# Windowed attention and a 3x3 convolution: the attention's output projection from one float32 product to three float16 products, with the halves made on GpSimd

## The diff under test

The output projection's weights are kept as two float16 matrices, the rounded value and the remainder, in place of one in float32. ScalarE's copy of `ps_o` goes to a ring of two groups in float32. GpSimd gets two more instructions in each turn, between the normalising product and the subtraction of the maximum: it makes the float16 high half of the group of turn `n-5` and then the low half, both into buffers that hold two units. TensorE's float32 product becomes three float16 products, high by high, low by high and high by low, summed in the same PSUM bank, and it waits for the low half in place of ScalarE's copy.

```diff
-        wo = sb("wo", C, F32)
+        wo_h, wo_l = sb("wo_h", C, F16), sb("wo_l", C, F16)
...
-                    dve.tensor_copy(wo[:], rawn[:, SPANS[1][0]:SPANS[1][1]])
+                    dve.tensor_copy(wo_h[:], rawn[:, SPANS[1][0]:SPANS[1][1]]).then_inc(w_qh, 1)
                     dve.tensor_copy(wq_h[:], rawn[:, 0:3 * C]).then_inc(w_qh, 1)
-                    dve.wait_ge(w_qh, 1)
+                    dve.wait_ge(w_qh, 2)
+                    dve.tensor_tensor(wo_l[:], rawn[:, SPANS[1][0]:SPANS[1][1]], wo_h[:], ALU.subtract)
...
-            of = sb("of", 2 * 1024, F32, pb)
+            of = sb("of", 2 * 256, F32, pb)
+            oh, ol = sb("oh", 2 * 1024, F16, pb), sb("ol", 2 * 1024, F16, pb)
...
                             if g == 0:
-                                pe.wait_ge(sem["of_done"], (u - 1) * GROUPS)
+                                pe.wait_ge(sem["ol_done"], (u - 1) * GROUPS)
                             need(pe, sem["x1_done"], n - 2 * GROUPS)
                             returned_ps_y(u, g)
                             ob = slot % 2
-                            pe.matmul(ps_y[:, 0:QP], wo[:], of[:, ob * 1024 + g * QP:ob * 1024 + (g + 1) * QP],
-                                      start=True, stop=True).then_inc(sem["y_mm"], 1)
+                            o_at = slice(ob * 1024 + g * QP, ob * 1024 + (g + 1) * QP)
+                            pe.matmul(ps_y[:, 0:QP], wo_h[:], oh[:, o_at], start=True, stop=False)
+                            pe.matmul(ps_y[:, 0:QP], wo_l[:], oh[:, o_at], start=False, stop=False)
+                            pe.matmul(ps_y[:, 0:QP], wo_h[:], ol[:, o_at], start=False, stop=True
+                                      ).then_inc(sem["y_mm"], 1)
...
                             act.wait_ge(sem["o_mm"], n - 3)
-                            need(act, sem["y_mm"], (u - 2) * PAR)
-                            act.copy(view(of, 0, 128, ((slot - 1) % 2) * 1024 + g * GW * QN,
-                                          [[QP, PAR], [1, GW * QN]]),
-                                     view(ps_o, 0, 128, 0, [[GW * QN, PAR], [1, GW * QN]])
-                                     ).then_inc(sem["of_done"], 1)
+                            need(act, sem["ol_done"], n - 5)
+                            act.copy(of[:, b0 * 256:(b0 + 1) * 256], ps_o[:, 0:256]).then_inc(sem["of_done"], 1)
...
+                        if on(n - 5, GT):
+                            v, vg, vslot = (u - 1, g - 1, slot - 1) if g else (u - 2, GROUPS - 1, slot - 2)
+                            pool.wait_ge(sem["of_done"], n - 4)
+                            need(pool, sem["y_mm"], (v - 1) * PAR)
+                            at = (vslot % 2) * 1024 + vg * GW * QN
+                            dims, src = [[QP, PAR], [1, GW * QN]], view(of, 0, 128, b1 * 256, [[GW * QN, PAR], [1, GW * QN]])
+                            pool.tensor_copy(view(oh, 0, 128, at, dims), src).then_inc(sem["oh_done"], 1)
+                            pool.wait_ge(sem["oh_done"], n - 4)
+                            pool.tensor_tensor(view(ol, 0, 128, at, dims), src, view(oh, 0, 128, at, dims), ALU.subtract
+                                               ).then_inc(sem["ol_done"], 1)
```

More of the change, by code:

```diff
@@ L391, in conv_preact_program @@
                      "b_done", "e_done", "s2_done", "max_done", "sub_done", "exp_done", "sum_done", "rcp_done",
-                     "norm_done", "t_mm", "pt0_done", "pt1_done", "v_mm", "vf_done", "o_mm", "of_done", "y_mm",
+                     "norm_done", "t_mm", "pt0_done", "pt1_done", "v_mm", "vf_done", "o_mm", "of_done", "oh_done", "ol_done", "y_mm",
                      "x1_done", "x1_read", "x1_stored", "zeroed", "st_used", "edges", "tiles_done", "turned", "flags_done", "all_tiles")
```

## What the kernel has to compute

```python
x = x + attention(group_norm(x), W_qkv, W_out, rel_height, rel_width)
x = x + conv3x3(group_norm(x) * tile_mask, weight) + bias

def attention(x, ...):            # 8x8 query windows, 12x12 key windows, 4 heads of 32
    q, k, v = split(einsum('bchw,oc->bohw', x, W_qkv))
    s = einsum('bnd,bmd->bnm', q * SCALE, k) + rel_pos_emb(q * SCALE) + FIXED_MASK
    out = einsum('bnm,bmd->bnd', softmax(s), v)
    return einsum('bchw,oc->bohw', out, W_out)      # the output projection
```

## Baseline

| | before |
|---|---|
| time, median of 3 runs (lowest to highest) | 3497.68 us (3497.41 to 3499.49) |
| the profiled execution: its own time, its span | 3496.82 us, 3495.0 us |
| TensorE matmuls, busy | 3273.6 us (94%) |
| VectorE, busy | 3267.8 us (93%) |
| ScalarE, busy | 2818.6 us (81%) |
| GpSimd, busy | 2168.9 us (62%) |
| output projection on TensorE, 1024 instructions | 332.5 us |
| GpSimd idle before the subtraction of the maximum, waiting for VectorE | 461.6 us |
| GpSimd idle before the normalising product, waiting for VectorE | 312.4 us |

### Profiler output for the unedited kernel

One profiled execution on the slowest core, in us unless ns is written; L12 is line 12 of the kernel. 1 busy time (PEld: TensorE's weight loads), 2 busy tenths in 40 slices (PEclk: granted clock), 3 DMA queues, 4 the chain that ended last, 5 costly groups with the idle time before them and its releaser, 6 DMA issues. The chain is left out here.

```text
span 3495.0 us, 134713 instructions
## 1 busy us (share of the span) xinstructions
PE 3273.6 (94%) x55822; PEld 2222.8 (64%) x55822; DVE 3267.8 (93%) x6167; ACT 2818.6 (81%) x4951; POOL 2168.9 (62%) x2815
## 2 busy tenths in 40 slices
PE   0699999999999999899999999999699999999999
PEld 0477777777777777677777777777244444444444
DVE  9799999999999999999999999999799888888887
ACT  0688888988888889799999999997667767777674
POOL 1466666666666666566666666665556665656654
PEclk9999999999999999999999999999799999999999
DMA  9334443344433433333333333332433333443332
GB/s 402 105 109 124 124 120 114 114 124 124 122 115 111 118 90 92 81 91 92 91 91 93 94 94 94 94 94 81 163 136 150 149 151 149 161 151 148 152 149 85
DMA packets 433694, 431.51 MB, mean 123 GB/s; under 512 B 10176, under 2 KB 406336, under 8 KB 414656
## 3 DMA queue, kind: packets, MB, share of 16 engines
q1 hardware_dynamic: 433088, 422.91, 37.5%
HBM read 288.39 MB, written 134.48 MB: 121 GB/s over the span
## 5 line engine op out<-in xcount | busy, mean ns | idle before, releaser
L1119 POOL TENSOR_TENSOR sb_tf<-sb_cf 128x1024 f32<-128x1024 f32 x256 | 610.4, 2385 | 415.9 <-DVE sb_tl L1100 387.0
L593 PEld LDWEIGHTS ps_s<-sb_kf,sb_qb 128*64 128x64 f32 x16384 | 523.9, 138 | 190.5 <-issue 98.8
L737 DVE TENSOR_TENSOR sb_qb<-ps_q,sb_own_head 128x1024 f32<-128x1024 f32 x512 | 621.1, 1213 | 12.1 <-PE ps_q L530 11.7
L893 POOL TENSOR_TENSOR sb_scores<-sb_scores,sb_smax 128x288 f32<-128x288 f32 x512 | 343.6, 671 | 461.6 <-DVE sb_smax L716 461.6
L593 PE MATMUL ps_s<-sb_kf,sb_qb 128*64 128x54 f32 x16384 | 592.7, 225 | 19.5 <-issue 12.7
L1005 PE MATMUL ps_c<-sb_th,sb_wc_h 128*128 128x512 f16 x1536 | 586.4, 382 | 23.7 <-DVE sb_tl L1100 23.6
L1005 PE MATMUL ps_c<-sb_tl,sb_wc_h 128*128 128x512 f16 x1536 | 585.4, 381 | 0.0
L1005 PE MATMUL ps_c<-sb_th,sb_wc_l 128*128 128x512 f16 x1536 | 585.4, 381 | 0.0
L887 POOL TENSOR_TENSOR sb_d<-sb_scores,sb_srcp 128x288 f32<-128x288 f32 x512 | 343.5, 671 | 312.9 <-DVE sb_srcp L686 312.4
L1034 ACT CAST sb_th<-sb_tf 128x1024 f16<-128x1024 f32 x256 | 263.9, 1043 | 274.9 <-POOL sb_tf L1119 273.8
L1100 DVE TENSOR_TENSOR sb_tl<-sb_tf,sb_th 128x1024 f16<-128x1024 f32 x256 | 426.8, 1667 | 17.2 <-ACT sb_th L1034 17.1
(11 more groups left out here) (131 smaller groups left out, 7219.1 us busy)
## 6 DMA issues: line engine op xcount, KB each, us to landing
sb_xc<-x SPq DMA_DIRECT2D x64, 1280.0 KB, 5.4
sb_x<-rows SPq DMA_DIRECT2D x128, 512.0 KB, 4.1
x<-sb_x SPq DMA_DIRECT2D x128, 512.0 KB, 3.8
out<-sb_oc SPq DMA_DIRECT2D x64, 1024.0 KB, 3.9
sb_xb<-rows SPq DMA_DIRECT2D x124, 520.0 KB, 5.9
sb_abuf<-rows SPq DMA_DIRECT2D x16, 2048.0 KB, 13.4
sb_st<-rows SPq DMA_DIRECT2D x64, 512.0 KB, 5.0
sb_xb<-rows SPq DMA_DIRECT2D x4, 780.0 KB, 11.3
```

What stands on the lines that cost most here:

```text
L593: last = pe.matmul(s_at, qb[:, qc:qc + QB], kf[:, kc:kc + KR], start=True, stop=True)
L737: dve.tensor_tensor(view(qb, 0, 128, vh * QBW + p * NW * QB, [[QB, NW], [QN, HEADS], [1, QN]]), view(ps_q, 0, 128, 0, [[QN, NW], [0, HEADS ...
L893: pool.tensor_tensor(view(sp_, 0, 128, b1 * NS, [[KN, PAIRS], [1, KN]]), view(sp_, 0, 128, b1 * NS, [[KN, PAIRS], [1, KN]]), view(smax, 0, ...
L1119: pool.tensor_tensor(tf[:, k * TF:(k + 1) * TF], view(cf, 0, 128, c0 + ra * W, [[2 * W, PAIRROWS], [1, W]]), view(cf, 0, 128, c0 + rb * W, ...
```

## Forecast, written ahead of the run

The prediction took VectorE to set the pace in attention, with TensorE beside it. It added 8 us in the first image and 31 in the second, together about 39 us, giving 3536 us, range 3496 to 3600.

## Measured

The edit hardly moved the run time (+0.43%).

| | before | after |
|---|---|---|
| time, median of 6 runs (lowest to highest) | 3497.02 us (3492.3 to 3499.49) | 3511.9 us (3507.94 to 3514.71) |
| ratio to before, 95% interval | | 1.0043 (1.003 to 1.0056) |
| the profiled execution: its own time, its span | 3496.82 us, 3495.0 us | 3513.03 us, 3511.2 us |
| TensorE matmuls, busy | 3273.6 us | 3189.8 us |
| VectorE, busy | 3267.8 us | 3268.9 us |

The kernel became 0.43% slower. VectorE's work is the same to 1.1 us, so 15.1 of the 16.2 us between the two spans are idle time of VectorE: 227.2 us before, 242.3 after (span less busy time).

What follows compares the result with a forecast made beforehand.

Steps and rivals of the forecast that it cites:

- the ring: Attention stage: subtraction of the maximum about 0.4 us later, with exp, row sum, reciprocal and next normalising product hanging on it.
- TensorE would wait once in four groups for the low half: At a unit's first projection: GpSimd would deliver the low half late, so TensorE waits about 0.6 us.
- 0.12 us a group in the second image, 31 us: Second image's attention, 256 groups: the later subtraction was charged 0.12 us a group, 31 us.
- The delay itself: GpSimd's turn: 1.25 us of added work against a 0.86 us gap, so the subtraction starts about 0.4 us later.
- the neighbours that priced them: GpSimd's added instructions: priced by a 264-column copy at 0.42 us and a subtraction into float16 at 0.73 us.
- 8 us predicted: First image's attention, 256 groups: 0.03 us a group, since VectorE's slack takes most of the 0.4 us delay.
- TensorE's term: Output projection: little gain, three float16 products showing 0.58 us against 0.59 for the float32 product.
- The other side of the forecast, 3472 us: Second image: GpSimd's work fits the gaps, float16 products stream 0.1 us a group faster where TensorE paces; faster had 0.11.

## Review

### Why the direction was right and the size wrong

**The main cause.** GpSimd's two added instructions delay the subtraction of the row maximum, which sits in a ring with exp, the row sum, the reciprocal and the normalising product. With these two instructions added to the old kernel and the float32 product left as it was, the kernel took 3508.08 us against 3497.21: 11 us more, where the whole change costs 15. The three float16 products without GpSimd's work took 3493.57 us, 3.6 us less. The two together would make 7 us; the rest of the 15 comes only with both at once, and there the trace shows TensorE, with less to do and waiting for GpSimd's low half, falling to half its clock. In the profiled executions the second image, which the ring lengthens, lost 9.4 us, and the first, which the clock lengthens, 7.3. The prediction named the ring, and that TensorE would wait once in four groups for the low half; both are in the trace.

**The step that failed: 0.12 us a group in the second image, 31 us.** The whole change was forecast to cost 39 us and cost 15, and this is the term that was off. Measured are 0.030 us a group in the steady part, and 9.4 us for that image in all. Of the 0.030, one wait behind a fall of TensorE's clock is 0.006, and the ring 0.024, as in the kernel with GpSimd's two instructions alone (4.446 us a group against 4.422). The term was too large in two ways.

- The delay itself. The prediction set 1.25 us of added work against a gap of 0.86 us and expected the subtraction 0.4 us later. The two instructions took 1.11 us from the first's start to the subtraction's, because the copy and the subtraction were 0.02 and 0.06 us shorter than the neighbours that priced them, the wait between them was 0.08 and not 0.1 (a guess that no row had shown), and the next instruction started 0.04 us before the second had ended. The gap is 0.93 us in three turns of four, not 0.86. On average, the subtraction started 0.20 us after the maximum ended in three turns of four; before, 0.08. So the delay was 0.12 us there, not 0.4.
- Where it counts. The prediction charged the ring with 0.12 us in every group. In three of a unit's four turns in the second image exp starts later than the subtraction would allow (ScalarE is still busy), or the row sum starts later than exp would allow (VectorE still has a reduction of 1.2 us to do). Only in the one turn without such a reduction does exp follow the subtraction by 0.03 us and the row sum exp by 0.03. There nearly the whole delay arrives: the row sum's wait in that turn went from 0.24 to 0.34 us. A delay of about 0.1 us in one turn of four is 0.03 us a group.

**The first image: 8 us predicted, 7.3 measured, by another cause; the near agreement is luck.** The prediction charged it to the same ring. With GpSimd's two instructions alone that image took 4.560 us a group against 4.564 before, so the ring costs nothing there: VectorE has work in every turn. What it lost came mostly from TensorE. Its product is shorter and it waits for the low half, so it stands idle about 1.3 us in most units. The prediction saw that wait and charged nothing for it. At four places the clock then fell to half for 3.4 us, and VectorE waited 1.10 to 1.66 us for the query projection, 5.2 us in all. Two of the falls came behind single waits of 1.96 and 2.32 us near the start, two where a wait of 1.3 us was followed by a pause in the middle of the scores.

Leaving out the wait alone did not help (4.592 us a group): the idle time moved to another place and the clock still fell three times. With a fourth product, which makes TensorE's work about as long as before, the clock did not fall between 164 and 1237 us and the image took 4.570 us a group. Whether the longer work or the shifted pauses did that is open. This rests on one profiled execution of each kernel; in the other five timed executions of the kernel after, too, the granted clock over the whole span was only 0.989 or 0.990, against 0.990 to 0.992 in the 25 of before. The pauses in the scores come whole multiples of 256 TensorE instructions apart, in the kernel before too; by the traces TensorE is then waiting for its next instructions to be loaded, which no run tested.

**TensorE's term.** The prediction gave the three products 0.58 us against 0.59, from float16 products 0.14 us apart. They started 0.11 us apart and lasted 0.27, which is 0.49 us. The saving is real, about 0.1 us a group, which would be 51 us over all groups, but the products alone brought 3.6 us, because TensorE does not set the pace. The other side of the forecast, 3472 us, would have needed TensorE to pace the second image and GpSimd's work to fit; neither held.

**The wait for the low half.** Predicted 0.6 us once a unit, found 0.77 in the second image and about 1.3 in the first. In the second image it costs VectorE almost nothing in steady work: without it that image went from 4.452 to 4.446 us a group, and the difference is the one wait behind the fall of the clock at 1476 us.

**The order of GpSimd's turn.** With the maximum subtracted before the halves are made, the wait for the low half became 2.70 us and TensorE's clock fell in nearly every unit (41 of 42 between 1500 and 2400 us): 3914.74 us. The Trainium skill, in "TensorE: Matmul & The Clock Gate", section "HAM oscillation — how this bites in real kernels", describes a loop whose every tile waits and starts again at the slow clock; the trace of that kernel agrees, with the scores at 1.96 us in place of 1.14. With that wait taken away as well, the kernel took 3530.56 us, because VectorE then waited 0.7 us a unit for the sum of the relative positions, which GpSimd reached late.

### What to carry to other kernels

A delay on a ring of engines is to be charged to the turns in which every link waits for the one before it, found by the start of each link after the end of the last; here that was one turn in four. Work put on an engine that is 62% busy is not free when its idle time lies inside a ring, and moving it about in the turn only changes which ring it lengthens. Making TensorE's work shorter where another engine paces it adds idle time to TensorE, and in these runs its clock fell to half behind some of that idle time, though not behind all of it.

### What the runs showed of the hardware

- TensorE's clock fell from 2.4 to 1.2 GHz after waits of 1.3 us with a second pause of 0.32 or 0.36 us close behind, after single waits of 1.96 and 2.32 us, and after pauses of 1.67 to 1.76 us, though TensorE was busy 278 us of 300 in the stretch from 500 us. The length of the wait alone does not decide: it did not fall behind pauses of 1.59 and 1.64 us in the kernel without the wait, nor behind waits of 1.73 and 2.08 us in the kernel with four products. In the second image a wait of 0.77 us in every unit brought no such fall between 1500 and 2400 us, where the granted clock was 1.00.
- A wait of 2.70 us in every unit brought it in 41 of 42 units, and the kernel lost 417 us by the longer wait and the slower clock together, where 23 to 53 had been expected.
- TensorE paused in the middle of the scores, in the kernel before as in those after, by up to 1.4 us before and 1.76 us without the wait for the low half, whole multiples of 256 of its instructions apart; each pause ended 2.2 to 2.8 us after a 16 KB packet had started on its instruction queue.
- On GpSimd the cast of 128x256 float32 values to float16 took 0.40 us and the subtraction with two inputs 0.67. The Trainium skill ("GPSIMD Engine Reference", section "3.1 Elementwise — side-by-side cycle accounting") puts an instruction with two inputs at a floor set by one shared read port; the trace agrees in that the instruction with two inputs took 0.27 us more on the same shape, though no run here shows the port itself.
